# Identity products on TensorE ahead of the first scores of both attention layers

### Which function is being tuned?

```python
scores = jnp.einsum('bqhd,bkhd->bhqk', q, k) * scale + bias[None]
attn = jax.nn.softmax(scores, axis=-1)
out = jnp.einsum('bhqk,bkhd->bqhd', attn, v)
...
x = x + _L0_xattn_ref(_layernorm(x, axis=-1), ctx_1024, ctx_1024, 16)
x = x + _L0_ffn_ref(_layernorm(x, axis=-1), ...)
x = x + _L1_xattn_ref(_layernorm(x, axis=-1), ctx_1024, ctx_1024, ...)
x = x + _L1_ffn_ref(_layernorm(x, axis=-1), ...)
```

### Which lines change?

A helper `fill` does identity products into `ps_out`. Four of them are added to each half step with a negative number, in both layers. In layer 0 the row of 30 identity products ahead of the loop becomes one of 240; in layer 1 a row of 20 is added behind the products of the output bias, ahead of the waits. Nobody reads what they write.

```diff
+RAMP_FILL = 4
...
+                def fill(n):
+
+                    for _ in range(n):
+                        pe.matmul(m.ps_out[:, 0:P], m.ident[:], m.ident[:], start=True, stop=True)
+
                 def keep_awake(n):
 
                     for _ in range(n):
...
                 if layer == 1:
                     bias_out()
+                    keep_awake(20)
                     pe.wait_ge(misc_free, len(first))
                     pe.wait_ge(v_ready, 2 * B)
                     pe.wait_ge(bo_ready, 1)
                 if layer == 0:
-                    keep_awake(30)
+                    keep_awake(240)
                 for t in steps:
                     for half in range(2):
                         scores(2 * t + half)
                         maxima_scores(2 * (t + AHEAD) + half)
                         early(t, half)
                         weigh(t - 1, half)
+                        if t < 0:
+                            fill(RAMP_FILL)
                         for job in jobs_at.get((t, half), []):
```

### What did one profiled run look like?

The page is one execution under the profiler, slowest core; times in us unless marked ns, Lnnn a source line. Parts: engine busy times, 40 slices in busy tenths (PEclk is TensorE's granted clock), DMA queues, the critical chain, the costliest instruction groups (busy, mean ns, idle before and its releaser), DMA issues. The chain is left out here.

```text
span 984.3 us, 17580 instructions
## 1 busy us (share of the span) xinstructions
PE 896.4 (91%) x6772; PEld 617.5 (63%) x6772; DVE 642.0 (65%) x1105; ACT 552.1 (56%) x837; POOL 340.2 (35%) x351
## 2 busy tenths in 40 slices
PE   4279999999898999999779999999989799999997
PEld 3123444444658999999653344444445799999997
DVE  7588989998451111111497778888769579866685
ACT  2138877777243233233324776675657477777883
POOL 7597674000001232231240431011002536766541
PEclk9559999999699999999885999999899999999999
DMA  7779493502459999997773517260002457777875
GB/s 262 171 223 213 120 202 71 97 3 69 163 194 403 379 343 343 343 324 256 161 198 67 135 59 139 90 132 25 2 26 99 132 167 214 229 237 234 276 206 146
DMA packets 58759, 176.03 MB, mean 179 GB/s; under 512 B 8480, under 2 KB 32416, under 8 KB 45952
## 3 DMA queue, kind: packets, MB, share of 16 engines
q1 hardware_dynamic: 42464, 139.26, 47.1%
q0 software_dynamic: 13008, 29.37, 11.0%
q10 hardware_dynamic: 3216, 6.43, 1.8%
HBM read 133.48 MB, written 40.50 MB: 177 GB/s over the span
## 5 line engine op out<-in xcount | busy, mean ns | idle before, releaser
L1124 DVE TENSOR_REDUCE a_neg_row<-ps_ring 128x2 f32<-128x1024 f32 x256 | 307.2, 1220 | 59.4 <-PE ps_ring L833 57.9
L993 ACT ACTIVATE a_probs<-ps_ring 128x1024 f32<-128x1024 f32 x256 | 261.5, 1025 | 107.5 <-PE ps_ring L848 107.2
L867 PE MATMUL ps_out<-a_probs,a_vaug 128*32 128x256 f32 x2048 | 168.7, 403 | 3.1 <-ACT a_out_sb L999 2.2
L833 PE MATMUL ps_ring<-a_ka,a_qa 52*128 52x512 f32 (+1 forms) x512 | 124.3, 487 | 33.0 <-DMA a_ka<-scratch_k_scr 21.0
L848 PE MATMUL ps_ring<-a_qa,a_ka 56*128 56x512 f32 (+1 forms) x512 | 132.7, 515 | 5.7 <-DVE a_neg_row L1124 5.4
L1425 ACT ACTIVATE e_hid<-ps_ring,e_wts 128x128 f32<-128x128 f32 x184 | 52.2, 370 | 116.3 <-PE ps_ring L1513 75.8
L848 PEld LDWEIGHTS ps_ring<-a_qa,a_ka 56*128 56x128 f32 (+1 forms) x512 | 49.4, 189 | 94.8 <-issue 56.8
L833 PEld LDWEIGHTS ps_ring<-a_ka,a_qa 52*128 52x128 f32 (+1 forms) x512 | 53.4, 205 | 65.9 <-ACT a_probs L993 21.3
L867 PEld LDWEIGHTS ps_out<-a_probs,a_vaug 128*32 128x32 f32 x2048 | 41.6, 109 | 81.7 <-issue 75.9
L1513 PEld LDWEIGHTS ps_ring<-e_xst,e_wts 128*128 128x128 f32 x736 | 87.3, 195 | 2.0 <-issue 0.8
L1513 PE MATMUL ps_ring<-e_xst,e_wts 128*128 128x128 f32 x736 | 87.6, 278 | 0.6 <-DVE e_xst L1594 0.6
(11 more groups left out here) (316 smaller groups left out, 1406.1 us busy)
## 6 DMA issues: line engine op xcount, KB each, us to landing
a_probs<-in_w SPq DMA_DIRECT2D x32, 1024.0 KB, 5.4
e_wts<-in_w SPq DMA_DIRECT2D x23, 1156.0 KB, 8.5
e_wts<-in_w SPq DMA_DIRECT2D x23, 1024.0 KB, 7.9
a_qa<-scratch_q_scr SPq DMA_DIRECT2D x28, 384.0 KB, 8.8
a_ka<-scratch_k_scr SPq DMA_DIRECT2D x28, 384.0 KB, 7.4
scratch_q_scr<-a_qst POOLq DMA_DIRECT2D x36, 256.0 KB, 4.1
scratch_k_scr<-a_kst POOLq DMA_DIRECT2D x9, 512.0 KB, 13.6
scratch_q_scr<-a_qst SPq DMA_DIRECT2D x12, 256.0 KB, 3.2
```

Of the source, the lines that this page charges most:

```text
L833: ins = pe.matmul(to[:, par], qa[rows, b % 2, g, p, qt * P:(qt + 1) * P], ka[rows, b % 2, g, p], start=True, stop=True)
L867: ins = pe.matmul(m.ps_out[VW * h:VW * (h + 1), cols], vaug[:, b % NV, kc, HG * g + h], probs[:, t % 3, h, cols], start=(kc == 0 and half ...
L993: nc.scalar.activation(probs[:, t % 3, 2 * half:2 * half + 2], unit("s", n), ACT.Exp, scale=HD ** -0.5).then_inc(exp_done, 1)
L1124: dve.tensor_reduce(neg_row[:, s % 3, qt, :, p], unit("m", n), AX.X, ALU.max, negate=True).then_inc(mx_read, 1)
```

### What were the times without the change?

| | |
|---|---|
| time, median of 3 runs | 981.71 us (975.98 to 990.45) |
| profiled execution, own time | 986.22 us |
| its span | 984.3 us |
| mean granted clock of TensorE | 0.935 of full speed |
| busy: PE / DVE / ACT / POOL | 896.4 / 642.0 / 552.1 / 340.2 us |
| layer 0, granted clock at 16 to 24 / 24 to 28 / 28 to 72 / 72 to 76 / 76 to 84 us | 1.00 / 0.78 / 0.50 / 0.75 / 1.00 |
| layer 0, PE busy in 60 to 64 us / in 68 to 72 us | 2.99 / 4.00 us |
| layer 1, granted clock at 502 to 506 / 506 to 510 / 510 to 538 us | 1.00 / 0.69 / 0.50 |

### Did it help?

The edit cost 3.4% of the run time.

The changed kernel takes 1018.25 us (median of 6 runs, 1015.99 to 1021.08) against 983.75 us before. The ratio is 1.0344, with a 95% interval of 1.0308 to 1.0379: 34 us slower. The profiled execution took 1021.08 us, with a span of 1019.2 us.

What follows compares the result with a forecast made beforehand. DVE was taken to pace the half steps ahead of the scores, half-clock TensorE to cost time only behind them. Gains less late starts, 4.5 - 3.6 + 5.5 - 1.1, gave about 5 us off 981.7: 977 us, range 970 to 986.

Steps and rivals of the forecast that it cites:

- An identity product takes 3.51/30 = 0.117 us.: Row ahead of layer 0's loop: one product takes 0.117 us, so 240 last 28.1 us, from 17.8 to 45.9 us.
- 3.6 us in the sum: Layer 0: the 240 products end at 45.9 us, first rows landed by 42.25 us, so 3.6 us late on the path.
- The sum has no term for the fills: Half steps ahead of the scores: 4.5 - 3.6 + 5.5 - 1.1 us counts clock gains and late starts only.
- The 20 products make layer 1 only 1.1 us late.: Layer 1's added row: 20 products take 2.3 us where PE waited 1.26 us, so 1.1 us late.
- The gain stands on a full clock at the first scores.: Six half steps from the first scores to the clock's return, 13.3 and 15.3 us, would take 9.3 and 10.3 us.
- The full clock gives 4.5 and 5.5 us.: Layers 0 and 1: 4 and 5 us gained in six half steps, plus 0.5 us per layer from shorter first products.
- Slower by over 2%: Outcome for the whole kernel, given a chance of 0.05, against 0.92 for within 2% and 0.03 for faster.

Runs made afterwards that it cites:

- the kernel with 120, two and 5: Against the changed kernel: layer 0 row cut from 240 to 120 products, fill from four to two, layer 1 row from 20 to 5; 982.60 us, again 981.95 us.

### Why was the prediction wrong?

The forecast was 977 us, about 5 us faster; the kernel takes 1018.25 us. The main cause is one price that was too low by half: what an identity product costs on PE. The row of 240 such products in layer 0 kept PE busy until 69 us, while the rows of queries and keys that it should bridge can be used from about 42 to 43 us. That alone is 26.65 us of the 34.9 us between the two profiled spans.

1. **"An identity product takes 3.51/30 = 0.117 us." This is the step that failed.** The row it was read from counts instructions, and an f32 product is two of them. The listing also began at 18 us, in the middle of the row, and so showed 30 of its 60 instructions. The record of the whole line in the kernel before, where the program asks for 30 products in layer 0, says so (columns: count, then min/median/max ns of one, start of the first and the last):

```profile
L750 PE MATMUL ps_out<-ident x60: 274/275/422, 13.0 to 21.0; 128*128 128x128 f32 x60
```

   After the change 240 products are 480 instructions and 55.84 us, which is 0.233 us each over the row, twice the forecast's price. The row also begins at 13.1 and not at 17.8 us. It ends at 69.0 instead of the forecast 45.9 us, while the rows of queries and keys land at 41.7 to 43.2 us in the five kernels whose row ends before them. That is 26.65 us on the path, against 3.6 us in the sum. With the row alone cut to 120 products, the first products for the maxima started at 43.18 instead of 68.90 us, and the ratio to the kernel before fell from 1.0344 to 1.0092: three quarters of the loss.

2. **The sum has no term for the fills, as if they cost nothing. Wrong, by the same price.** Four products are 0.93 us and not 4 x 0.117 = 0.47 us. A half step takes 1.52 us of PE where DVE paces it at about 1.1 us, and the 16 half steps take 7.25 us more in layer 0 and 7.31 us more in layer 1. With two products in a fill, which take the 0.47 us that four would at 0.117 us each, half steps were 1.07 us apart and the loss in them was nearly gone (16 of them took 18.93 and 17.23 us, against 18.62 and 17.07 us before).

3. **The 20 products make layer 1 only 1.1 us late. Wrong, by the same price.** They took 4.63 us, and from the bias products ahead of them to the first products for the maxima layer 1 took 5.42 instead of 2.28 us, 3.1 us late. With 5 products it took 2.3 us, as before.

4. **The gain stands on a full clock at the first scores. The fills held it through the half steps ahead of the scores, and no further.** There the granted clock was 1.00 in both layers with fills of four and of two. PE was busy for 23.65 of the 24 us from 70 to 94 us with fills of four in the changed kernel, and for 17.60 of the 18 us from 42 to 60 us with fills of two in the kernel with 120, two and 5. Which lower share would have been enough no run shows. It didn't last behind them: in the changed kernel it fell at 109 us, after PE had waited for DVE for 0.58 and 0.77 us, and was at 0.50 from 110 to 112 us. Without fills PE was busy for 2.43 of the 4 us from 44 to 48 us, the clock fell to 0.69 there and was 0.50 at 48 to 52 us, and the kernel took 984.57 us, as before (ratio 0.9986, 0.9953 to 1.0020).

5. **The full clock gives 4.5 and 5.5 us. Near in the changed kernel up to the seventh half step with scores (5.6 and 5.4 us), and too high for what lasts.** (The terms of this estimate add up to 9.1 and 10.1 us for the six half steps, not 9.3 and 10.3; they took 7.7 and 9.9 us.) Part of the 5.6 and 5.4 us can be DVE's lead and not the clock: in the kernel with fills of two and four extra products in each of the two half steps of step 0, where DVE set the pace ahead of the scores and the clock was 1.00 all through in the profiled execution, the same six half steps were 4.2 and 3.3 us shorter than before. With both rows and the fill near the durations that 0.117 us a product gave, the kernel took 0.9953 (0.9916 to 0.9990) and in a second comparison 0.9985 (0.9953 to 1.0018) of the time of before: 1.5 to 5 us, not 9 to 11, and the second cannot be told from no change.

   What takes the rest back is shown in part. Right behind the first scores, past the last fill, PE waits for DVE three times for 0.5 to 0.8 us, and the granted clock falls to 0.50: for 3.4 us with both rows and the fill cut (its second profile), for 10.2 us with the fill alone cut. In the former PE was busy for 2.65 of the 4 us from 62 to 66 us, with three waits of 0.54 to 0.77 us. Where the extra products in step 0 filled those waits, PE was busy for 4.00 of the same 4 us and the clock stayed at 1.00 in the profiled execution. That these waits bring the clock down is the author's reading of the two profiles; how much idle it takes is not shown. But of the 3.8 us that layer 0 had then gained at its ninth half step with scores, 1.3 us were left sixteen half steps later, as PE waited for DVE and for a transfer of maxima. The median of that kernel showed no gain (ratio 1.0016, 0.9988 to 1.0043). Its profiled execution was the fastest of twelve with the highest mean clock, so what the others did behind the first scores is open.

6. **Slower by over 2% had a chance of 0.05.** It came, and not by a lost clock: the granted clock was 1.00 ahead of the scores, and the 3.4 us at half clock behind the first scores of layer 0 went with only 1.8 us lost. The kernel is slower because the products that held the clock stood in the way of the work.

### What carries over to other kernels?

Price work that only keeps TensorE awake from its duration per program-level product, taken over a whole recorded line, and not from a row's count: here one f32 product is two recorded instructions and 0.233 us. Such work was free here only where it ended before the wait it filled (120 products, but not 240) and stayed under the pace of the engine that sets the stage (two products in a half step, but not four). A half-speed clock in the profile is worth only what PE was the last to finish: here 47.8 and 30.7 us at half clock were worth some 5 us at most, in the kernels whose extra products delayed nothing.

### What did the runs show that was not expected?

- With the rows of 240 and 20 kept and two products in a fill (ratio 1.0277), the granted clock fell after PE had been busy for 2.31 of 4 us (89 to 93 us), with no idle over 0.8 us on its timeline; nothing ahead of the scores had warned of it.
- The time at half clock in that place was 10.2 us in this kernel, and 3.4 us in the second profile of the one with 120 products, two and 5, though both had much the same three waits of PE for DVE ahead of it (0.54 to 0.77 us).
- The clock also falls late in layer 1, where nothing was changed, by a different amount in each profile (3.4, 13.6 and 27.2 us at half clock, for stretches of 109.3, 113.4 and 118.9 us). So a change of a few us in another place can't be read from the time of a single execution.
- The cast of 32 columns on DVE took 0.19 us in the median of its 32 uses and up to 1.37 us, in the kernel with the extra products in step 0. The long one, at 74.0 us, stood beside a multiplication on GpSimd of 1.28 us (74.05 us). That the two contend was not tested.
